# A two-layer graph network on one core: VectorE takes a block's logits before it makes one-hots

## The chip, the cores and the metric

The kernel runs on one core of a Trainium2 chip. The metric is the device time of one launch in microseconds (us). The engines are PE (matrix products), DVE (VectorE), ACT (ScalarE), POOL (GpSimd) and SP, which issues DMA transfers.

## The reference

There are N = 6250 nodes with D = 256 features, and 106250 edges sorted by their target (50000 drawn pairs in both directions and a loop at each node). Between a layer norm with ReLU and a residual addition stand two layers of this:

```python
logits = z @ envW[l] + envb[l]                       # 4 experts
weights = softmax(logits)
agg = scatter_mean(z[col], row, N)                   # mean over the incoming edges
combined = concatenate([agg, z], axis=-1)
outputs = einsum('nd,kdo->nko', combined, W[l]) + z[:, None, :]
z = relu(einsum('nk,nko->no', weights, outputs))
```

## The kernel before

The nodes are cut into 49 blocks of 128. Blocks are aggregated in two ways.

- **Sparse blocks** (33): their edges come in units of 256. POOL gathers the source rows of a unit with two indirect DMAs (line 720) into a ring of 12 units. DVE makes the one-hot matrices of the targets by comparison (`compare`, line 871: 128 x 512 for two units, 128 x 256 for one). PE multiplies one-hots and rows (lines 1257 and 1262), after a wait for the one-hots ahead of units 0, 1, 3, 5 and 7 (`s_ohset`). In this data every sparse block has 9 or 10 units. `compare_first` makes the one-hots of units 0 to 2, `compare_next` those of 3 to 9, and `compare_rest` loops over any beyond.
- **Dense blocks** (16): a matrix of edge counts is multiplied with all of z, which is held on chip. ACT turns the counts into floats, stage by stage (line 1057), and PE multiplies each stage (lines 1295 and 1297). The counts are made in layer 0, from window keys on DVE (lines 911 and 914), and stored.

Each layer has a prologue and 16 rounds of three **slots**, k = 0, 1, 2. A slot finishes one block and aggregates the next. It begins with PE's `logits_of` (line 1316). For the block that it finishes, DVE adds the bias (line 936) and takes the negative maximum (938), ACT takes exponentials (1111), DVE makes the weights (942, 943), and PE makes the experts' products (1328), which DVE combines under these weights (948). For the block that it aggregates, DVE reads z (`keep_z`, line 922), PE transposes it (`turn_z`, 1231), ACT copies it (1094), and with that the next slot's `logits_of` can start; the mean (931) goes the same way (`turn_mean`, then ACT's line 1098). In slot k = 0 a sparse block is aggregated and in k = 1 a dense one, with units 0 to 7 of the following sparse block between the stages; k = 2 adds the rest of that block. Layer 1 writes its result in line 964; layer 0 splits its result in two parts (969, 971).

The order of instructions on each engine is the order in which the program is written; nothing reorders it. Engines wait for each other by semaphores (`take`, line 101). `units_of` reads a block's first and last unit from a table, the plan, into registers of the engine's sequencer (line 677, a TENSOR_LOAD and some register operations); `dense_no` (674) does the same for a dense block's number. SP only loads the gather indices and rows here. On PE, `unit` takes the units in rising order, and in slot k = 0 `turn_z` follows the last unit.

## Time and profile before

| | |
|---|---|
| median of 3 runs | 2421.15 us (2412.19 to 2439.7) |
| profiled execution, its span | 2427.2 us, 2425.4 us |
| busy share of the span | PE 74%, POOL 49%, DVE 37%, ACT 24% |
| mean granted clock of PE | 0.896 |
| `compare`, 128 x 512 and 128 x 256 | 264 of 686 ns, 132 of 426 ns |
| slot k = 0, layer 0 | 17.5 to 20.2 us, most 18.3 |
| slot k = 0, layer 1, with 12 gathers issued in it | 21.84, 21.86, 22.33 us |
| the same with 14 or 15 | ten slots, 24.57 to 25.24 us |
| the same with 16 or 17 | 28.70 and 27.47 us (and the first round's, 29.38) |
| unit 5 on PE in that slot, after its start | 9.5 us in six rounds, 10.3 to 10.6 in nine |
| PE's wait for z_in, slot k = 0, layer 0 | 1.07 to 1.24 us in six rounds, 1.58 to 1.72 in nine, none in the first |
| end of the weights to unit 5, dense slots | 3.00 to 3.26 us |

A slot is counted from the start of its `logits_of` to that of the next. In the timelines a bracket tells how long the engine was idle before the instruction and what ended that: an instruction of another engine, its own sequencer at a wait ("DVEq L101") or "issue", when no wait is recorded. Loads of the plan, branches and register work run on the sequencer and appear as such idle time.

### The profile page before, as it was taken

What the parts mean: (1) busy time and instruction counts of PE and PEld (TensorE: products, weight loads), DVE (VectorE), ACT (ScalarE), POOL (GpSimd) and SP (SyncE); (2) the same over time, 40 slices, a digit from 0 to 9 for tenths busy, and PEclk for the clock granted to TensorE, in tenths of its full rate; (3) what the DMA queues carried; (4) which work ended last, traced back from release to release, by engine and by line L of the source; (5) the groups of instructions that cost most, each with busy time, mean ns of one, the idle gap of its engine ahead of it and who ended that gap; (6) DMA issues with size and microseconds to landing.
All of it is one profiled execution on the core that took longest, in us unless ns stands there. A gap on an engine that the chain in (4) does not pass through costs nothing. (4 is left out here: it accounts for less than half of the span.)

```text
span 2425.4 us, 35831 instructions
## 1 busy us (share of the span) xinstructions
PE 1790.3 (74%) x8534; PEld 1228.9 (51%) x8535; DVE 888.9 (37%) x2017; ACT 575.7 (24%) x1254; POOL 1196.2 (49%) x1193
## 2 busy tenths in 40 slices
PE   2157777787777777786777287887878878788788
PEld 2035554455554445554554155555556555555555
DVE  6644334443434443434443022332323333223332
ACT  3212322232232322322323011111111111111121
POOL 4654354543545454555442655554444544555453
PEclk9989888898998998989899588898898989899899
DMA  6854454544554454554446855555555555555554
GB/s 215 261 151 139 135 162 129 151 115 141 160 152 144 147 144 129 161 156 144 143 131 206 325 166 164 165 161 162 167 165 158 176 157 169 169 162 167 151 170 117
DMA packets 160202, 393.34 MB, mean 162 GB/s; under 512 B 36989, under 2 KB 61080, under 8 KB 160180
## 3 DMA queue, kind: packets, MB, share of 16 engines
q0 software_dynamic: 92544, 302.70, 43.4%
q10 hardware_dynamic: 33000, 59.36, 6.8%
q1 hardware_dynamic: 34636, 31.01, 4.1%
q8 instruction: 11, 0.18, 0.0%
q14 instruction: 11, 0.09, 0.0%
HBM read 347.61 MB, written 45.37 MB: 162 GB/s over the span
## 5 line engine op out<-in xcount | busy, mean ns | idle before, releaser
L720 POOL DMA_INDIRECT ring<-zp_dram,gather_idx x1152 | 1151.1, 999 | 1154.0 <-PE agg_ps L1262 516.8
L1295 PE MATMUL agg_ps<-zp,stage 128*128 128x258 f32 x1568 | 508.5, 353 | 207.2 <-PEq L101 129.2
L1257 PE MATMUL agg_ps<-ring,onehot 128*128 x1248 | 422.5, 364 | 107.8 <-PEq L101 62.1
L1295 PEld LDWEIGHTS agg_ps<-zp,stage 128*128 128x128 f32 x1568 | 343.4, 219 | 308.2 <-issue 306.2
L1328 PE MATMUL mix_ps<-w_sb,turned_z 128*128 128x512 f32 x784 | 441.2, 668 | 8.7 <-issue 4.4
L1297 PE MATMUL agg_ps<-zp,stage 128*128 128x256 f32 x1568 | 441.2, 309 | 0.0
L1328 PE MATMUL mix_ps<-w_sb,turned_m 128*128 128x512 f32 x784 | 414.6, 634 | 1.8 <-PEq L101 1.0
L1057 ACT ACTIVATE stage<-counts_sb 128x512 fp32r<-128x512 uint8 (+1 forms) x416 | 244.9, 603 | 675.7 <-ACTq L101 636.5
L1297 PEld LDWEIGHTS agg_ps<-zp,stage 128*128 128x128 f32 x1568 | 343.5, 219 | 33.8 <-issue 33.7
L1262 PE MATMUL agg_ps<-ring,onehot 128*128 x1248 | 341.9, 298 | 15.2 <-issue 14.7
L1257 PEld LDWEIGHTS agg_ps<-ring,onehot 128*128 128x128 f32 x1248 | 252.6, 202 | 174.3 <-issue 172.6
L1262 PEld LDWEIGHTS agg_ps<-ring,onehot 128*128 128x128 f32 x1248 | 253.1, 203 | 61.8 <-issue 61.7
L948 DVE SCALAR_TENSOR_TENSOR mix<-mix_ps,wts,mix 128x256 f32<-128x256 f32 x392 | 188.9, 482 | 225.3 <-DVEq L101 159.8
L871 DVE TENSOR_TENSOR onehot<-nodes,dst_t 128x512 fp32r<-128x512 f32 (+1 forms) x396 | 216.0, 600 | 121.6 <-issue 103.6
L1328 PEld LDWEIGHTS mix_ps<-w_sb,turned_z 128*128 128x128 f32 x784 | 140.9, 211 | 63.7 <-issue 62.7
L1328 PEld LDWEIGHTS mix_ps<-w_sb,turned_m 128*128 128x128 f32 x784 | 135.6, 202 | 61.1 <-issue 60.1
L1069 ACT ACTIVATE counts_sb<-win_ps 128x490 uint8<-128x490 f32 x199 | 119.6, 601 | 110.4 <-ACTq L101 108.7
L922 DVE TENSOR_TENSOR z_in<-zp 128x256 f32 (+1 forms) x98 | 41.5, 424 | 272.6 <-issue 142.6
L942 DVE RECIPROCAL rsum<-ex 128x1 f32<-128x1 f32 x98 | 15.8, 161 | 323.3 <-DVEq L101 155.5
L1094 ACT ACTIVATE turned_z<-turn_ps 128x256 f32<-128x256 f32 x98 | 37.5, 383 | 403.9 <-ACTq L101 359.4
L1231 PE MATMUL turn_ps<-ident,z_in 128*128 128x128 f32 x196 | 42.7, 302 | 109.7 <-PEq L101 105.1
L931 DVE TENSOR_SCALAR mean<-agg_ps,rcnt 128x256 f32<-128x256 f32 x98 | 47.4, 484 | 198.3 <-DVEq L101 186.0
(156 smaller groups left out, 1030.2 us busy)
## 6 DMA issues: line engine op xcount, KB each, us to landing
ring<-zp_dram,gather_idx POOLq DMA_INDIRECT x1152
zp_dram<-zp SPq DMA_DIRECT2D x7, 1792.0 KB, 6.6
a_dram<-counts_sb ACTq DMA_DIRECT2D x16, 784.0 KB
zp_dram<-parts ACTq DMA_DIRECT2D x49, 256.0 KB
zp<-zp_dram SPq DMA_DIRECT2D x4, 1792.0 KB, 15.3
counts_sb<-a_dram ACTq DMA_DIRECT2D x17, 400.0 KB
parts<-in_x ACTq DMA_DIRECT2D x48, 128.0 KB
counts_sb<-a_dram ACTq DMA_DIRECT2D x16, 384.0 KB
```

The costliest lines, as they stand in the source:

```text
L720: pool.indirect_dma_start(out=ring[:, k, t, 0:2 * D].bitcast(F32), out_offset=None, in_=zp_dram[l], in_offset=bass.IndirectOffsetOnAxis(ap ...
L871: return nc.vector.tensor_tensor(onehot[:, place:place + units, :, :].rearrange("p u t n -> p (u t) n"), nodes[:].unsqueeze(1).to_broadcas ...
L931: nc.vector.tensor_scalar(mean[:], agg_ps[:, bank, 0:D], rcnt[:, bass.ds(blk, 1)], None, ALU.mult).then_inc(s_mean, 1)
L948: ins = nc.vector.scalar_tensor_tensor(out=mix[:], in0=mix_ps[i][:, k * D:(k + 1) * D], scalar=wts[:, i * (K // 2) + k:i * (K // 2) + k + ...
L1057: nc.scalar.activation(stage[:, g % 2, 0:n, :], counts_sb[:, g * STAGE:g * STAGE + n, :], ACT.Copy).then_inc(s_staged, 1)
L1069: nc.scalar.activation(counts_sb[:, :, at:at + 2 * WIN].rearrange("p c (v n) -> p c v n", n=WIN), two, ACT.Copy).then_inc(s_evac, 1)
L1231: mm = pe.transpose(turn_ps[:, 0, c, :], z_in[:, c * P:(c + 1) * P], ident[:])
L1257: mm = pe.matmul(agg_ps[:, bank, 0:D + 2], onehot[:, place, t, :], rows[:, :, D:2 * D + 2], start=place == 0 and t == 0, stop=True, skip_g ...
L1262: mm = pe.matmul(agg_ps[:, bank, 0:D], onehot[:, place, t, :], rows[:, :, 0:D], start=False, stop=True, skip_group_check=True)
L1295: pe.matmul(agg_ps[:, bank, 0:D + 2], stage[:, g % 2, i, :], zp[:, c, D:2 * D + 2], start=c == 0, stop=True, skip_group_check=True)
L1297: mm = pe.matmul(agg_ps[:, bank, 0:D], stage[:, g % 2, i, :], zp[:, c, 0:D], start=False, stop=True, skip_group_check=True)
L1328: mm = pe.matmul(mix_ps[i][:, :], (turned_z, turned_m)[what][:, c, :], w[:, i * HALF:(i + 1) * HALF], start=what == 0 and c == 0, stop=wha ...
```

## The change

DVE's part of a slot is written in another order. It takes the logits first. The one-hots of the next units are made in two pieces: units 3 and 4 behind the logits, units 5 to 9 behind the softmax weights. Each piece loads the plan by itself. The loop `compare_rest` moves behind the first half of the combination. The prologue calls both pieces one after the other. No other engine's program changes.

```diff
--- before.py
+++ after.py
@@ -891,15 +891,17 @@
                         compare(lo, 0).then_inc(s_ohset[0], 1)
                         compare(lo + 1, 1, 2).then_inc(s_ohset[1], 1)
 
-                    def compare_next(blk):
+                    def compare_next(blk, half):
 
                         lo, hi = units_of(dve, blk)
-                        compare(lo + 3, 3, 2).then_inc(s_ohset[2], 1)
-                        compare(lo + 5, 5, 2).then_inc(s_ohset[3], 1)
-                        compare(lo + 9, 9)
-                        compare(lo + 7, 7, 2).then_inc(s_ohset[4], 1)
-                        dve.reg_mov(others_from, lo + PLACES)
-                        dve.reg_mov(others_to, hi)
+                        if half == 0:
+                            compare(lo + 3, 3, 2).then_inc(s_ohset[2], 1)
+                        else:
+                            compare(lo + 5, 5, 2).then_inc(s_ohset[3], 1)
+                            compare(lo + 9, 9)
+                            compare(lo + 7, 7, 2).then_inc(s_ohset[4], 1)
+                            dve.reg_mov(others_from, lo + PLACES)
+                            dve.reg_mov(others_to, hi)
 
                     def window_keys(dn, g, i):
 
@@ -975,7 +977,8 @@
                         first = l == 0
                         zero = dve.snap(rounds * 0)
                         compare_first(sparse_block(dve, zero, 0))
-                        compare_next(sparse_block(dve, zero, 0))
+                        compare_next(sparse_block(dve, zero, 0), 0)
+                        compare_next(sparse_block(dve, zero, 0), 1)
                         if not first:
                             dve.wait_ge(s_zload[0], 16)
                         keep_z(0)
@@ -995,16 +998,16 @@
                             dn1 = dense_no(dve, r + 1)
                             for k in range(ORDER):
                                 build = first and k in GROUP_AT
+                                take_logits(l)
                                 if k != DENSE_AT + 1:
-                                    compare_next(sparse_block(dve, r, k + 1 if k <= DENSE_AT else k))
-                                if k != DENSE_AT:
-                                    compare_rest()
-                                take_logits(l)
+                                    compare_next(sparse_block(dve, r, k + 1), 0)
                                 if build:
                                     g = GROUP_AT[k]
                                     of = dn1 if k > DENSE_AT else dn
                                     window_keys(of, g, 0)
                                 take_weights()
+                                if k != DENSE_AT + 1:
+                                    compare_next(sparse_block(dve, r, k + 1), 1)
                                 if first and k:
                                     split()
                                 if build:
@@ -1015,6 +1018,8 @@
                                 take(dve, s_zs)
                                 keep_z(block_of(dve, r, dn, k + 1))
                                 combine_half(0)
+                                if k != DENSE_AT:
+                                    compare_rest()
                                 take_mean(l, block_of(dve, r, dn, k + 1), bank_of(k))
                                 if first and k == DENSE_AT:
                                     dve.sem_inc(s_zused, 1)
```

On DVE, in slot k = 0 of layer 0, the rows ran so before (L677 is the load of the plan, L871 a comparison, L936 and L938 the logits and their maximum, L911 and L914 window keys, L942 and L943 the weights, L922 z_in):

```order
L677 TENSOR_LOAD plan
...
L871 TENSOR_TENSOR onehot<-nodes,dst_t 128x512
...
L871 TENSOR_TENSOR onehot<-nodes,dst_t 128x512
...
L871 TENSOR_TENSOR onehot<-nodes,dst_t 128x256
...
L871 TENSOR_TENSOR onehot<-nodes,dst_t 128x512
...
L936 TENSOR_TENSOR logits<-lg_ps,bias 128x4
L938 TENSOR_REDUCE negmax<-logits 128x1
...
L911 TENSOR_TENSOR win_lo<-lo,lo_w 128x512
...
L914 TENSOR_TENSOR win_key<-key,key_w 128x980
L942 RECIPROCAL rsum<-ex 128x1
L943 TENSOR_SCALAR wts<-ex,rsum 128x5
...
L922 TENSOR_TENSOR z_in<-zp 128x256
```

and with the change, where lines behind 904 stand two or more further down:

```order
L938 TENSOR_TENSOR logits<-lg_ps,bias 128x4
L940 TENSOR_REDUCE negmax<-logits 128x1
...
L677 TENSOR_LOAD plan
...
L871 TENSOR_TENSOR onehot<-nodes,dst_t 128x512
...
L913 TENSOR_TENSOR win_lo<-lo,lo_w 128x512
...
L916 TENSOR_TENSOR win_key<-key,key_w 128x980
L944 RECIPROCAL rsum<-ex 128x1
L945 TENSOR_SCALAR wts<-ex,rsum 128x5
L677 TENSOR_LOAD plan
...
L871 TENSOR_TENSOR onehot<-nodes,dst_t 128x512
...
L871 TENSOR_TENSOR onehot<-nodes,dst_t 128x256
...
L871 TENSOR_TENSOR onehot<-nodes,dst_t 128x512
```

The logits have moved ahead of the plan's load and of all comparisons; one comparison stands between them and the first window keys, and three, behind a second load, between the weights and what follows them.

On DVE, in the dense slot k = 1 of layer 0, which in layer 1 is the same but for the split in the last row, the rows before were:

```order
L677 TENSOR_LOAD plan
...
L871 TENSOR_TENSOR onehot<-nodes,dst_t 128x512
...
L871 TENSOR_TENSOR onehot<-nodes,dst_t 128x512
...
L871 TENSOR_TENSOR onehot<-nodes,dst_t 128x256
...
L871 TENSOR_TENSOR onehot<-nodes,dst_t 128x512
...
L936 TENSOR_TENSOR logits<-lg_ps,bias 128x4
L938 TENSOR_REDUCE negmax<-logits 128x1
L942 RECIPROCAL rsum<-ex 128x1
L943 TENSOR_SCALAR wts<-ex,rsum 128x5
L969 TENSOR_SCALAR parts<-z_out 128x256
```

and with the change:

```order
L938 TENSOR_TENSOR logits<-lg_ps,bias 128x4
L940 TENSOR_REDUCE negmax<-logits 128x1
L677 TENSOR_LOAD plan
...
L871 TENSOR_TENSOR onehot<-nodes,dst_t 128x512
L944 RECIPROCAL rsum<-ex 128x1
L945 TENSOR_SCALAR wts<-ex,rsum 128x5
L677 TENSOR_LOAD plan
...
L871 TENSOR_TENSOR onehot<-nodes,dst_t 128x512
...
L871 TENSOR_TENSOR onehot<-nodes,dst_t 128x256
...
L871 TENSOR_TENSOR onehot<-nodes,dst_t 128x512
...
L971 TENSOR_SCALAR parts<-z_out 128x256
```

Here too three of the four comparisons, with a load of their own, have moved from ahead of the logits to behind the weights.

## Rows read from the trace of the kernel before

**Rows 1.** Busy us by stretch: both layers' rounds; columns as the first row names them.

```profile
core 0: us, PE busy (x) PEld busy (x) DVE busy (x) ACT busy (x) POOL busy (x), PEclk, DMA share, GB/s
156.60:1322.90 1166.30, 889.00 (x4349) 606.48 (x4349) 489.69 (x1019) 333.97 (x719) 562.68 (x536) 0.90 0.49 144
1378.80:2412.70 1033.90, 834.73 (x3932) 577.23 (x3933) 299.44 (x750) 192.63 (x448) 518.65 (x545) 0.90 0.56 164
```

**Rows 2.** Timeline of DVE, layer 1, slot k = 0 from 1711.52: start, duration, instruction.

```profile
1715.23 0.43 DVE L964 SCALAR_TENSOR_TENSOR z_out<-mix,parts 128x256 f32<-128x256 f32 x1 [0.47 <-DVEq L101]
1718.06 2.29 DVE L871 TENSOR_TENSOR onehot<-nodes,dst_t 128x512 fp32r<-128x512 f32 x4 [2.41 <-issue]
1720.27 0.15 DVE L936 TENSOR_TENSOR logits<-lg_ps,bias 128x4 f32<-128x4 f32 x1
...
1721.79 0.23 DVE L943 TENSOR_SCALAR wts<-ex,rsum 128x5 f32<-128x5 f32 x1 [0.16 <-issue]
1723.07 0.43 DVE L922 TENSOR_TENSOR z_in<-zp 128x256 f32 x1 [1.05 <-issue]
```

**Rows 3.** Timeline of PE, the same slot: first matmuls of units 3 and 5.

```profile
1719.27 0.38 PE L1257 MATMUL agg_ps<-ring,onehot 128*128 x1 [2.65 <-PEq L101]
...
1721.04 0.68 PE L1257 MATMUL agg_ps<-ring,onehot 128*128 x1
```

**Rows 4.** Timeline of ACT, the same slot.

```profile
1719.24 0.38 ACT L1098 ACTIVATE turned_m<-turn_ps 128x256 f32<-128x256 f32 x1 [8.77 <-issue]
1720.94 0.30 ACT L1111 ACTIVATE ex<-logits,negmax 128x4 f32<-128x4 f32 x1 [1.31 <-issue]
```

**Rows 5.** Timeline of PE, two slots k = 0 of layer 1: logits, unit 8, next logits.

```profile
1581.91 0.51 PE L1316 MATMUL lg_ps<-envw_sb,turned_z 128*128 128x4 f32 x4
...
1595.85 0.38 PE L1257 MATMUL agg_ps<-ring,onehot 128*128 x1 [1.20 <-issue]
...
1603.75 0.47 PE L1316 MATMUL lg_ps<-envw_sb,turned_z 128*128 128x4 f32 x3 [0.63 <-PEq L101]
...
2093.65 0.50 PE L1316 MATMUL lg_ps<-envw_sb,turned_z 128*128 128x4 f32 x4
...
2106.00 0.36 PE L1257 MATMUL agg_ps<-ring,onehot 128*128 x1
...
2118.22 0.98 PE L1316 MATMUL lg_ps<-envw_sb,turned_z 128*128 128x4 f32 x4 [6.55 <-PEq L101]
```

**Rows 6.** Busy us in 3 us near the second slot's end; columns as in rows 1.

```profile
2114.00:2117.00 3.00, 0.00 (x0) 0.00 (x0) 0.00 (x0) 0.00 (x0) 1.72 (x2) 0.50 0.51 145
```

**Rows 7.** Timeline of POOL, the same two slots: the last gather of each.

```profile
1599.67 0.94 POOL L720 DMA_INDIRECT ring<-zp_dram,gather_idx  x1 [0.30 <-issue]
...
2115.08 0.95 POOL L720 DMA_INDIRECT ring<-zp_dram,gather_idx  x1 [0.30 <-issue]
```

**Rows 8.** Timeline of DVE, layer 0, slot k = 0 from 1031.59.

```profile
1041.14 0.23 DVE L943 TENSOR_SCALAR wts<-ex,rsum 128x5 f32<-128x5 f32 x1 [0.16 <-DVEq L101]
...
1044.64 0.42 DVE L922 TENSOR_TENSOR z_in<-zp 128x256 f32 x1
```

**Rows 9.** Timeline of PE, that slot and the dense one after it.

```profile
1039.44 0.68 PE L1257 MATMUL agg_ps<-ring,onehot 128*128 x1
...
1045.21 0.41 PE L1231 MATMUL turn_ps<-ident,z_in 128*128 128x128 f32 x2 [1.58 <-PEq L101]
...
1062.35 0.36 PE L1295 MATMUL agg_ps<-zp,stage 128*128 128x258 f32 x1 [4.12 <-PEq L101]
```

**Rows 10.** Timeline of ACT, the dense slot from 1049.90.

```profile
1061.58 1.15 ACT L1057 ACTIVATE stage<-counts_sb 128x512 fp32r<-128x512 uint8 x2 [8.30 <-ACTq L101]
```

**Rows 11.** Line 677 on DVE's sequencer, 1716.9 to 1719: durations min/median/max, starts.

```profile
L677 DVEq FUSED_REGOPS  x2: 82/136/190, 1717.1 to 1717.5; - x2
```

**Rows 12.** Timeline of DVE, layer 1, dense slot from 2118.22.

```profile
2131.73 0.46 DVE L943 TENSOR_SCALAR wts<-ex,rsum 128x5 f32<-128x5 f32 x1 [0.16 <-DVEq L101]
```

**Rows 13.** Timeline of PE, the same dense slot: unit 5.

```profile
2135.19 0.29 PE L1257 MATMUL agg_ps<-ring,onehot 128*128 x1
```

**Rows 14.** Timeline of POOL, layer 0, slot k = 0 from 1031.59.

```profile
1042.03 1.41 POOL L720 DMA_INDIRECT ring<-zp_dram,gather_idx  x1 [0.30 <-POOLq L101]
```

## The prediction

> **What bounds the kernel now.** I first read the busy time by layer [rows 1]. No engine fills either layer: of the 1166.3 us of layer 0's rounds PE is busy 889.0 us and DVE 489.7, of the 1033.9 us of layer 1's PE 834.7 and DVE 299.4, and the DMA share is only 0.49 and 0.56. So a change of order counts only where a wait that it moves ends a slot. The change touches slots k = 0 and k = 1 of both layers, 64 slots, and I read one of each kind engine by engine.
>
> In slot k = 0 of layer 1, DVE ends the result at 1715.65, idles 2.41 us (the round's jump and three loads of the plan by its sequencer), makes four compares in 2.29 us, and only then takes the logits, at 1720.27 [rows 2]. PE waits 2.65 us for the first of these compares, at unit 3 [rows 3]: its only large wait on DVE there, and the change does not shorten it. ACT ends its copy of the turned mean at 1719.62, but gets the logits' maximum so late that it starts the exponentials at 1720.94 [rows 4]. That is the 1.3 us which the new order frees.
>
> What ends this slot is something else. One slot of this kind starts at 1581.91, has unit 8 at 1595.85 (13.94 later) and ends at 1603.75: 21.84 long. Another starts at 2093.65, has unit 8 earlier, at 2106.00 (12.35 later), and is 24.57 long [rows 5]. PE's progress through the units does not set the length. Near its end the second has 3 us in which PE, DVE and ACT all do nothing while the DMA engines move 145 GB/s [rows 6]. The first slot issues 12 gathers on POOL, the last at 1599.67; the second 14, the last at 2115.08 [rows 7]. Two gathers, one every 1.25 us (0.95 and a gap of 0.30), are 2.5 us, nearly all of the 2.73 by which the slots differ. Over the 15 later slots of this kind it is the same: 12 gathers in three slots of 21.8 to 22.3 us, 14 or 15 in ten of 24.6 to 25.2, 16 or 17 in two of 27.5 and 28.7. The burst starts behind unit 0, whose compare the change leaves alone. So I read the slot as set by its gathers; which wait ties PE to their end no row names.
>
> In slot k = 0 of layer 0, PE's last wait is 1.58 us for z_in [rows 9], which stands behind the window keys on DVE [rows 8]. In the slot after it PE waits 4.12 us, and ACT 8.30 us until 1061.58 [rows 9, 10], again behind a burst of gathers: room for what the slot before hands on late.
>
> **The change, term by term.** Times to come are estimates from the rows named.
>
> *The third plan load leaves the logits' path.* Its first step is at 1717.1 and the compare follows at 1718.06, so 0.97 us [rows 2, 11]. Logits come at about 1717.2 instead of 1720.27, and the maximum ends at 1717.7.
>
> *First compare behind the logits.* Its load starts once the maximum is issued, at 1717.55, so it begins at about 1718.55 instead of 1718.06: unit 3 is 0.5 us later in 15 rounds of layer 1.
>
> *Weights earlier.* The exponentials move from 1720.94 to about 1719.5, bound by the mean's copy, and the weights from 1721.79 to 1720.4. Nothing picks up these 1.4 us, since z_in now stands behind three more compares.
>
> *Three compares behind the weights, with a second plan load.* 1720.4 + 0.97 = 1721.37 for the compare of units 5 and 6. A compare of two units takes 0.7, and PE starts 0.51 after its end (1719.27 against 1718.06 + 0.70 [rows 2, 3]), so unit 5 starts at 1722.55 instead of 1721.04: +1.5 us. That holds in six rounds; in nine PE reaches unit 5 by itself 0.9 later, at its lower clock, and loses about 0.65. All three compares end by 1723.0, so z_in stays at 1723.0 to 1723.1. If all of it passed on, layer 1 would lose 6 x 1.5 + 9 x 0.65 = 14.9 us. I count 0, because the gathers end the slot; without that cover the 14.9 would show.
>
> *The same in layer 0.* Three compares fewer stand before the weights, 2.29 - 0.70 = 1.6 us: they move from 1041.14 to 1039.55. The compares then run from 1040.5 to 1042.15, the second keys after them (3.27 us, from the end of the weights at 1041.37 to z_in at 1044.64 [rows 8]) and z_in comes at 1045.3, 0.7 later. Unit 5 moves from 1039.44 to 1041.7. Those 2.25 us use up PE's wait for z_in, so turn_z is 0.7 later in nine rounds; in six, where that wait was only 1.1 to 1.25, it is 1.1 later. If passed on: 9 x 0.7 + 6 x 1.1 = 12.9 us. The next slot's waits of 4.12 and 8.30 us take it: 0.
>
> *Dense slots (32).* Their exponentials stand behind ACT's stage fills, so taking the logits first gains nothing. The weights end at 2132.19 and unit 5 starts at 2135.19, 3.00 later, the least of all 32 [rows 12, 13]. Its compare now needs 0.97 of loading from 2131.75 on, 0.69, and 0.51 to PE: 2133.9. So 1.25 us are spare, and z_in has many microseconds of idle DVE before it: 0.
>
> *The loop for units beyond ten* has no unit in this data. What moves is the branch past it, under 0.3 us of sequencer in 64 slots, to a place beside waits for the mean: 0, bounds -1 to +5.
>
> *Prologues.* One more plan load in each layer, 0.97 each, layer 1's beside the reload of z: +1 to +2 us.
>
> *The neighbour on POOL.* Beside window keys in layer 0 a gather instruction took 1.41 us [rows 14], against 0.94 to 0.95 alone. About 0.5 us more compare time now falls into a layer 0 burst. One gather delayed by those 0.47 us in each of 16 rounds would be 7.5 us; bounds 0 and 7.5. I take +1, near the lower, because a compare is 0.7 us long where the keys beside that row fill 3.27 us. The Trainium skill ("SBUF — State Buffer", Who interferes with whom) says that GpSimd and VectorE share a port pair under an exclusive lock. By that rule the whole overlap would be lost, 0.5 x 16 = +8 us, and the sum below +10; the 1.41 us row shows a delay of 0.47 in a stretch that DVE's keys fill, so well short of the whole.
>
> **Sum:** 0 for the covered terms, +2 for prologues and POOL. The profiled execution took 2427.2 us and the median of the runs is 2421.15, 6 lower. I put the +2 on the median: 2423. A measurement tells about 1% (24 us) from no change here.
>
> **Rivals.**
> (a) *The gathers do not cover.* PE's delays reach the ends of the slots: 14.9 + 12.9 = +27.8, 2449 us; half would be 2435. For it: turn_z follows the units in PE's program order. Against: the two slots of rows 5. It decides if k = 0 slots with equal numbers of gathers become 0.7 to 1.5 us longer. Chance 0.16, of which 0.10 beyond 1%.
> (b) *A pair of gathers changes slots.* If the late units let only 12 start in the ten slots that have 14 or 15, 10 x 2.73 = 27 us go: 2394. Against it, those gathers then have to run later. If two more came in instead, the same upwards: 2448. Chances 0.09 (0.07 beyond 1%) and 0.06 (0.03 beyond).
> (c) *Dense slots lose their spare.* If the compare behind the weights comes 1 us later than the 1.25 us allow, 32 x 1 = +32: 2453. 0.04.
> (d) *The weights were the bound.* If a slot ended with its softmax, 1.4 x 15 and 1.6 x 16 would go: -47, 2374. Against: z_in, not the weights, is what PE waits for. 0.01.
> (e) *The forecast*, -9 to +11: 0.64.
>
> Faster by over 1%: 0.07 + 0.01 = 0.08. Slower: 0.10 + 0.03 + 0.04 = 0.17. Within: 0.75. The range 2402 to 2452 takes in (e), (a) and the upper half of (b). It leaves out (c), (d), the lower (b) and the edges that the runs' own spread (2412 to 2440) adds: nearly 0.2.
>
> **What would show it.** In layer 1's k = 0: logits 5.7 us into the slot instead of 8.75, a wait of 3.1 instead of 2.65 at unit 3, a new one at unit 5, z_in unmoved, lengths still going by the number of gathers. In layer 0: z_in 0.7 later, turn_z 0.7 to 1.1 later, and the dense slot after it shorter by as much. In the dense slots, no wait at unit 5. I am wrong if k = 0 slots of layer 1 grow with equal numbers of gathers, if the dense slots of layer 0 keep their lengths, or if PE waits at unit 5 of a dense slot.

## The result and the profile after

In ten runs of each on one chip the changed kernel took 2464.5 us (median; 2452.68 to 2478.9) and the kernel before 2433.36. The ratio is **1.0148, 95% interval 1.0107 to 1.0188**: slower, and above the top of the predicted range. The profiled execution took 2457.1 us, its span 2455.3, 29.9 more than before.

Two lines of the page of the profile, the busy times and the gathers' group (busy us, mean ns of one, idle us before them):

```profile
PE 1797.5 (73%) x8534; PEld 1239.7 (50%) x8535; DVE 891.2 (36%) x2017; ACT 571.1 (23%) x1254; POOL 1216.0 (50%) x1193
...
L720 POOL DMA_INDIRECT ring<-zp_dram,gather_idx x1152 | 1170.9, 1016 | 1163.2 <-PE agg_ps L1267 484.0
```

The same group stood at 1151.1 us, 999 ns each, before: the gathers became 19.8 us longer in sum. The rounds of both layers, which answer to [rows 1]:

```profile
146.80:1318.20 1171.40, 891.16 (x4348) 607.01 (x4349) 491.62 (x1019) 331.55 (x719) 576.18 (x540) 0.90 0.49 144
1374.90:2442.70 1067.80, 841.73 (x3934) 587.53 (x3934) 300.06 (x750) 190.44 (x448) 527.91 (x545) 0.89 0.55 159
```

The rounds begin 9.8 us earlier; layer 0's take 5.1 more, layer 1's 33.9 more, what lies between and behind them 0.7: 29.9. No engine of layer 1 has 34 us more work; PE has 7. The 33.9 divide into 10.0 in the first pair of slots k = 0 and 1 (44.48 + 31.09 against 29.38 + 36.17), 24.6 in the 15 pairs after it (379.8 + 467.1 against 369.8 + 452.5), and about -1 in k = 2.

One of those slots, layer 1's k = 0 from 1590.14. DVE:

```profile
1595.98 0.16 DVE L938 TENSOR_TENSOR logits<-lg_ps,bias 128x4 f32<-128x4 f32 x1 [1.54 <-DVEq L101]
...
1599.38 0.23 DVE L945 TENSOR_SCALAR wts<-ex,rsum 128x5 f32<-128x5 f32 x1 [0.16 <-issue]
1600.24 1.63 DVE L871 TENSOR_TENSOR onehot<-nodes,dst_t 128x512 fp32r<-128x512 f32 x3 [0.64 <-issue]
1601.79 0.42 DVE L924 TENSOR_TENSOR z_in<-zp 128x256 f32 x1
1614.13 0.48 DVE L950 SCALAR_TENSOR_TENSOR mix<-mix_ps,wts,mix 128x256 f32<-128x256 f32 x1 [11.92 <-DVEq L101]
```

PE, units 3 and 5, then the end; the row at 1607.02 holds the products of the first half, for which DVE waits:

```profile
1598.57 0.38 PE L1262 MATMUL agg_ps<-ring,onehot 128*128 x1 [3.17 <-PEq L101]
...
1601.44 0.98 PE L1262 MATMUL agg_ps<-ring,onehot 128*128 x1
...
1607.02 1.02 PE L1333 MATMUL mix_ps<-w_sb,turned_m 128*128 128x512 f32 x2
1608.27 0.41 PE L1236 MATMUL turn_ps<-ident,z_in 128*128 128x128 f32 x2 [0.22 <-issue]
1608.51 1.88 PE L1333 MATMUL mix_ps<-w_sb,turned_m 128*128 128x512 f32 x4
1614.83 0.98 PE L1321 MATMUL lg_ps<-envw_sb,turned_z 128*128 128x4 f32 x4 [4.43 <-PEq L101]
```

ACT:

```profile
1614.15 0.38 ACT L1099 ACTIVATE turned_z<-turn_ps 128x256 f32<-128x256 f32 x1 [13.91 <-ACTq L101]
```

POOL, the last two gathers of a run of 14 (none further than 0.31 from the one before), and the first of the next run:

```profile
1609.60 0.94 POOL L720 DMA_INDIRECT ring<-zp_dram,gather_idx  x1 [0.30 <-issue]
1610.84 0.95 POOL L720 DMA_INDIRECT ring<-zp_dram,gather_idx  x1 [0.30 <-issue]
1614.72 0.94 POOL L720 DMA_INDIRECT ring<-zp_dram,gather_idx  x1 [2.93 <-POOLq L101]
```

The upper half of the slot runs nearly as forecast. Then PE ends the first half's products at 1608.04 and `turn_z` at 1608.68, and nobody takes them up. ACT copies the turned z at 1614.15, and DVE takes up those products at 1614.13: 5.5 and 6.1 us later. Both come 2.3 us after the end of the run's last gather (1611.79). Nothing else that they need is under way: ACT and DVE only wait for PE here.

The trace also has the times at which semaphores change. The four that PE raises at the end of this slot, behind matmuls that end between 1608.04 and 1610.39, change one after the other between 1614.00 and 1614.13, some 0.04 us apart, and ACT and DVE react to theirs within 0.03 us. So the signals themselves are late, not the engines that wait for them. **PE's signals arrive late, and arrive together, when POOL's run of gathers is over.** The run is not independent of them, though: it ends because POOL too waits for PE, for a freed unit, and that semaphore changes just ahead of the four, at 1613.92.

Before, it was already so. In the slot of [rows 5] that starts at 2093.65, whose idle stretch [rows 6] shows, PE, ACT and DVE did this:

```profile
2107.77 1.02 PE L1328 MATMUL mix_ps<-w_sb,turned_m 128*128 128x512 f32 x2
2109.55 0.41 PE L1231 MATMUL turn_ps<-ident,z_in 128*128 128x128 f32 x2 [0.76 <-issue]
2109.80 1.88 PE L1328 MATMUL mix_ps<-w_sb,turned_m 128*128 128x512 f32 x4
...
2117.55 0.38 ACT L1094 ACTIVATE turned_z<-turn_ps 128x256 f32<-128x256 f32 x1 [12.76 <-ACTq L101]
...
2117.53 0.48 DVE L948 SCALAR_TENSOR_TENSOR mix<-mix_ps,wts,mix 128x256 f32<-128x256 f32 x1 [11.90 <-DVEq L101]
```

`turn_z` ends at 2109.96 and is copied 7.6 us later; the first half's products end at 2108.79 and are taken up 8.7 us later. Here too the semaphores of PE change together, between 2117.40 and 2117.52. A copy that is not held up follows in 0.12 us, so the time beyond that is a measure of the delay in each slot:

| slots k = 0 of layer 1, first round left out | before | after |
|---|---|---|
| copy of z, us into the slot | seven at 21.2 to 22.2, six at 23.9 to 24.0, 26.8, 28.0 | thirteen at 23.9 to 24.2, 26.9, 28.0 |
| copies not delayed (0.12 us) | 4 | 0 |
| delay in sum over all 16 slots (the first round's share) | 52.6 us (1.5) | 94.0 us (14.6) |
| sum of the 15 slots | 369.8 us | 379.8 us |
| sum of the 15 dense slots behind them | 452.5 us | 467.1 us |

So the seven copies that used to follow the 12th gather of a slot now follow the 14th. The dense slots pay for it too: behind the four undelayed copies they had taken 27.3 to 28.8 us, behind the others 30.95 on average; now all take 30.6 to 31.7. Two windows of before, behind an undelayed and a delayed copy, and one of after (columns as in [rows 1]):

```profile
1544.17:1572.83 28.66, 25.71 (x156) 20.96 (x155) 7.04 (x18) 7.93 (x16) 16.37 (x18) 0.94 0.60 167
...
2118.22:2149.60 31.38, 28.21 (x154) 22.82 (x155) 8.47 (x20) 8.65 (x18) 14.87 (x16) 0.85 0.46 128
```

```profile
2136.25:2167.36 31.11, 27.90 (x154) 22.74 (x155) 8.45 (x20) 8.56 (x18) 15.23 (x16) 0.86 0.47 128
```

PE is busy 2.2 to 2.5 us longer at a mean granted clock of 0.85 or 0.86 instead of 0.94, and DVE has two more operations, those that the late signal had pushed over. That the delay causes the lower clock is a reading, not shown.

Four of the seven slots say more. They are the four with undelayed copies, 24.67, 25.24, 24.79 and 25.15 us long, and the table of the kernel before counts them under 14 or 15 gathers. In the one from 1519.50 POOL's run ended with its 12th gather; the 13th starts when the copy is about to. PE, ACT, POOL:

```profile
1540.48 0.66 PE L1231 MATMUL turn_ps<-ident,z_in 128*128 128x128 f32 x2 [0.26 <-PEq L101]
1540.93 3.40 PE L1328 MATMUL mix_ps<-w_sb,turned_m 128*128 128x512 f32 x4
1544.17 0.51 PE L1316 MATMUL lg_ps<-envw_sb,turned_z 128*128 128x4 f32 x4
```

```profile
1541.26 0.38 ACT L1094 ACTIVATE turned_z<-turn_ps 128x256 f32<-128x256 f32 x1 [10.62 <-ACTq L101]
```

```profile
1541.12 0.94 POOL L720 DMA_INDIRECT ring<-zp_dram,gather_idx  x1 [2.89 <-POOLq L101]
```

PE works without a break from `turn_z` to the next logits, in this slot and in the other three. PE's own work ended these slots, not their gathers.

The prologue lost a delay that looks the same. Before, PE and DVE stood still there:

```profile
141.56 0.49 PE L1451 MATMUL agg_ps<-ident 128*128 128x128 f32 x2 [0.56 <-issue]
...
151.96 0.57 PE L1308 MATMUL win_ps<-win_key,win_lo 128*128 128x245 bf16 x2 [9.23 <-PEq L101]
...
150.95 0.16 DVE L929 TENSOR_SCALAR cnt<-agg_ps 128x1 f32<-128x1 f32 x1 [14.25 <-DVEq L101]
```

and after, DVE starts 0.4 us behind the same product:

```profile
140.05 0.63 PE L1456 MATMUL agg_ps<-ident 128*128 128x128 f32 x2
...
141.09 0.16 DVE L931 TENSOR_SCALAR cnt<-agg_ps 128x1 f32<-128x1 f32 x1
```

### The profile page after: what moved, and what is told of

It is laid out like the page before. It is cut to its first block and busy times, and to the rows that moved or that the text cites. A ratio compares the mean times of both kernels' runs of the same rounds, so it can differ in the third digit from the quotient of the medians.

```text
span 2455.3 us, 36061 instructions
## 1 busy us (share of the span) xinstructions
PE 1797.5 (73%) x8534; PEld 1239.7 (50%) x8535; DVE 891.2 (36%) x2017; ACT 571.1 (23%) x1254; POOL 1216.0 (50%) x1193
## 3 DMA queue, kind: packets, MB, share of 16 engines
q0 software_dynamic: 92544, 302.70, 42.9%
## 5 line engine op out<-in xcount | busy, mean ns | idle before, releaser
L720 POOL DMA_INDIRECT ring<-zp_dram,gather_idx x1152 | 1170.9, 1016 | 1163.2 <-PE agg_ps L1267 484.0
L1300 PEld LDWEIGHTS agg_ps<-zp,stage 128*128 128x128 f32 x1568 | 348.6, 222 | 316.1 <-issue 315.1
L1333 PE MATMUL mix_ps<-w_sb,turned_z 128*128 128x512 f32 x784 | 447.2, 676 | 3.6 <-issue 3.4
L1333 PE MATMUL mix_ps<-w_sb,turned_m 128*128 128x512 f32 x784 | 405.1, 621 | 1.1 <-PEq L101 0.2
L1302 PEld LDWEIGHTS agg_ps<-zp,stage 128*128 128x128 f32 x1568 | 348.0, 222 | 33.2 <-issue 33.1
L1262 PEld LDWEIGHTS agg_ps<-ring,onehot 128*128 128x128 f32 x1248 | 257.0, 206 | 203.5 <-issue 202.7
L1267 PEld LDWEIGHTS agg_ps<-ring,onehot 128*128 128x128 f32 x1248 | 258.1, 207 | 46.5 <-issue 46.3
L871 DVE TENSOR_TENSOR onehot<-nodes,dst_t 128x512 fp32r<-128x512 f32 (+1 forms) x396 | 221.7, 601 | 123.9 <-issue 104.9
L944 DVE RECIPROCAL rsum<-ex 128x1 f32<-128x1 f32 x98 | 15.8, 161 | 386.4 <-issue 221.5
L1321 PEld LDWEIGHTS lg_ps<-envw_sb,turned_z 128*128 128x128 f32 x392 | 61.5, 211 | 147.2 <-issue 147.2
L1321 PE MATMUL lg_ps<-envw_sb,turned_z 128*128 128x4 f32 x392 | 59.0, 256 | 101.7 <-PEq L101 92.9
## 6 DMA issues: line engine op xcount, KB each, us to landing
zp<-zp_dram SPq DMA_DIRECT2D x4, 1792.0 KB, 14.9
```

The lines of the kernel that those rows point to most:

```text
L720: pool.indirect_dma_start(out=ring[:, k, t, 0:2 * D].bitcast(F32), out_offset=None, in_=zp_dram[l], in_offset=bass.IndirectOffsetOnAxis(ap ...
L871: return nc.vector.tensor_tensor(onehot[:, place:place + units, :, :].rearrange("p u t n -> p (u t) n"), nodes[:].unsqueeze(1).to_broadcas ...
L1262: mm = pe.matmul(agg_ps[:, bank, 0:D + 2], onehot[:, place, t, :], rows[:, :, D:2 * D + 2], start=place == 0 and t == 0, stop=True, skip_g ...
L1267: mm = pe.matmul(agg_ps[:, bank, 0:D], onehot[:, place, t, :], rows[:, :, 0:D], start=False, stop=True, skip_group_check=True)
L1300: pe.matmul(agg_ps[:, bank, 0:D + 2], stage[:, g % 2, i, :], zp[:, c, D:2 * D + 2], start=c == 0, stop=True, skip_group_check=True)
L1302: mm = pe.matmul(agg_ps[:, bank, 0:D], stage[:, g % 2, i, :], zp[:, c, 0:D], start=False, stop=True, skip_group_check=True)
```

## Experiments

All ratios are against the kernel before in the same batch, that is, among the runs taken in turn with it on one chip. That kernel took 2433 to 2444 us (medians) in the first two batches and 2487 to 2499 in the other four, while the changed one took 2451 and 2465 in the two batches that have it; a ratio is read with that in mind. The columns are: median, ratio with its interval, and from one profile each the sums of 16 slots (layer and k) and the delay of the copy of z in layer 1's k = 0, as defined above.

| run | us | ratio [95%] | L0 k0 | L0 k1 | L1 k0 | L1 k1 | delay |
|---|---|---|---|---|---|---|---|
| before (first profile) | 2433.4 | 1 | 298 | 597 | 399 | 489 | 52.6 |
| after | 2464.5 | 1.0148 [1.0107, 1.0188] | 296 | 602 | 424 | 498 | 94.0 |
| x1_only_l1k0 | 2436.4 | 0.9956 [0.992, 0.9992] | 299 | 599 | 413 | 482 | 54.6 |
| x2_all_but_l1k0 | 2461.3 | 1.0078 [1.0046, 1.011] | 313 | 600 | 403 | 506 | 79.5 |
| x3_logits_first | 2490.5 | 1.0185 [1.0142, 1.0228] | 307 | 610 | 426 | 501 | 115.9 |
| x4_split_only | 2454.4 | 1.0045 [1.0011, 1.0079] | 298 | 613 | 403 | 496 | 29.4 |
| p1_prologue_only | 2468.1 | 0.988 [0.984, 0.9921] | 300 | 616 | 402 | 499 | 22.1 |
| p2_dense_only | 2497.9 | 0.9983 [0.9946, 1.0021] | 371 | 601 | 390 | 489 | 17.7 |
| p3_l0k0_only | 2448.7 | 0.9804 [0.976, 0.9848] | 301 | 605 | 397 | 501 | 20.8 |
| p4_rest_moved_only | 2502.4 | 1.0037 [1.0006, 1.0068] | 353 | 607 | 404 | 496 | 16.7 |
| after_again | 2451.2 | 0.9821 [0.9771, 0.9871] | 303 | 611 | 417 | 484 | 28.0 |
| p3_again | 2442.3 | 0.9795 [0.976, 0.9831] | 303 | 607 | 391 | 508 | 26.6 |
| light_before | 2505.3 | 1.0043 [1.0006, 1.008] | 341 | 603 | 401 | 497 | 36.9 |
| light_after | 2461.8 | 0.988 [0.9835, 0.9925] | 296 | 602 | 414 | 486 | 39.7 |
| flow2_before | 2406.7 | 0.97 [0.9653, 0.9748] | 327 | 578 | 281 | 568 | 0.1 |
| flow2_after | 2380.3 | 0.9568 [0.9516, 0.962] | 305 | 597 | 296 | 550 | 0.9 |
| flow2_all_but_l1k0 | 2385.3 | 0.956 [0.9499, 0.962] | 305 | 609 | 279 | 565 | 1.5 |
| flow3_all_but_l1k0 | 2476.3 | 0.9956 [0.9924, 0.9987] | 297 | 615 | 415 | 510 | 39.7 |
| one_before | 1999.6 | 0.8034 [0.7998, 0.807] | 304 | 415 | 280.5 | 396.8 | 0.0 |
| one_after | 1999.2 | 0.8045 [0.8009, 0.8081] | 296 | 404 | 293.6 | 404.2 | 11.8 |

**Which slot carries the loss.** A condition chooses the order for each slot; `None` makes all four comparisons at once. The second piece and `compare_rest` follow the same condition, and x1 has the old prologue. Cut to the main lines, against the changed kernel:

```diff
+moved = l == 1 and k == 0              # x1_only_l1k0
+moved = not (l == 1 and k == 0)        # x2_all_but_l1k0
+if not moved and k != DENSE_AT + 1:
+    compare_next(sparse_block(dve, r, k + 1), None)
...
 take_logits(l)
-if k != DENSE_AT + 1:
+if moved and k != DENSE_AT + 1:
     compare_next(sparse_block(dve, r, k + 1), 0)
```

> The new order in slot k = 0 of layer 1 alone; all other slots and the prologue as before. Theory A (the later units 3 and 5 in that slot bunch PE's work so that the slot always ends behind 14 gathers, at about 24.7 us, and the dense slot behind it starts at PE's lower clock): nearly the whole loss, +20 to +40 us, ratio 1.008 to 1.016, T with few slots k = 0 under 24 us. Theory B (a dense slot waits for the comparisons behind its weights): 0 +- 8. Theory C (DVE's moved comparisons slow the gathers of layer 0 on POOL): 0 +- 8.

> The new order everywhere but in slot k = 0 of layer 1. Theory A: -5 to +8 us, ratio within 0.4% of 1, and layer 1's slots k = 0 of several lengths again, 21.8 and 24.6. Theory B: the whole loss, about +30. Theory C: +15 to +30, with the mean of a gather instruction up from 999 to about 1016 ns.

x1 gained 0.4%, the other parts lost 0.8%. The theory that the late units of layer 1's k = 0 carry the loss falls. The two do not add up to the 1.5% either: the parts act on each other, or the batches differ. Layer 1's dense slots grew in x2, 489 to 506. In x1 the sum of its own slots grew from 399 to 413, 9 us of it in the first round.

**Which half of the edit.** x3 takes the logits first and makes all four comparisons directly behind them, in one piece, in the prologue too; x4 keeps units 3 and 4 ahead of the logits and the other three behind the weights. The lines that differ:

```diff
+compare_next(sparse_block(dve, r, k + 1), 0)       # x4_split_only: ahead
 take_logits(l)
-compare_next(sparse_block(dve, r, k + 1), 0)
+compare_next(sparse_block(dve, r, k + 1), None)    # x3_logits_first, without the second piece
```

> Logits first and compare_rest moved, but all four comparisons directly behind the logits with one load of the plan; nothing behind the weights. In layer 1's slot k = 0 unit 3 is then late as in the change, unit 5 is not. Theory A with unit 5 as the cause: within 8 us of before. Theory A with unit 3 as the cause: +20 to +35. Theory B: 0. Theory C: below half of the loss.

> The comparison of units 3 and 4 ahead of the logits as before, the other three behind the weights with a second load. Unit 3 is then on time in layer 1's slot k = 0, unit 5 late by more than in the change (the weights come later), about 12.3 us into the slot. Theory A with unit 5 as the cause: the loss or more, +25 to +45; with unit 3 as the cause: 0 +- 8. Theory B: +30 or more. Theory C: about the loss.

x3 is the slowest of the batch, has the largest delay, and its L1 k0 is as long as the change's, with no unit 5 to 9 behind the weights. So neither the split nor a late unit 5 is needed for a loss. Unit 3 is as late in x3 as with the change, 8.4 us into the slot; but it is nearly as late in x1 (8.3), which did not lose. x4 adds 0.45%.

**The remaining parts, one by one.**

```diff
+moved = False               # p1_prologue_only: the prologue's two calls alone
+moved = k == DENSE_AT       # p2_dense_only
+moved = l == 0 and k == 0   # p3_l0k0_only
```

p4 moves only `compare_rest`, which has no unit here.

> Only the prologues call the comparisons in two pieces, with a second plan load; every slot as before. The three kernels with such a prologue began layer 0's rounds at 146.7 to 146.9 us, those without at 156 to 157. Theory D1 (the loss comes from layer 0's slot k = 0): -10 to 0 us, the earlier start kept or given back. Theory D2 (from the dense slots): the same. Theory D3 (an earlier start only puts the rounds against the gathers in a worse phase): +10 to +20.

> The new order in the 32 dense slots alone. D2 (comparisons behind the weights, late in a dense slot, lengthen the stretches in which PE, DVE and ACT all stand still): +12 to +25 us, ratio 1.005 to 1.010. D1 and D3: 0 +- 8.

> The new order in layer 0's slot k = 0 alone. D1 (units 5 to 9 two microseconds later, z_in and turn_z 0.2 to 0.7 later, passed on to the dense slot behind): +10 to +20 us. D2 and D3: 0 +- 8.

> Only compare_rest (a test and a taken branch, no comparison in this data) moves from ahead of the logits to behind the first half of the combination, in k = 0 and k = 2. All theories: 0 +- 8 us. If it costs over 12 us, its branch in front of the mean is a cause that none of them has.

The dense slots' edit is worth nothing (0.9983), and p1's prologue alone gains 1.2%, which no theory had. The greater surprise is p3: 2% **faster**, the move in layer 0's k = 0 alone. Where that slot keeps the old order and the prologue too, its 16 slots took 371 us here in p2 and 353 in p4, not 298. In p2 the slot from 467.70, 30.69 long, shows why; PE, then ACT, then the 18th gather of an unbroken run from 471.60:

```profile
481.33 0.41 PE L1240 MATMUL turn_ps<-ident,z_in 128*128 128x128 f32 x2 [0.62 <-PEq L101]
482.06 1.03 PE L1337 MATMUL mix_ps<-w_sb,turned_m 128*128 128x512 f32 x2
489.13 1.92 PE L1337 MATMUL mix_ps<-w_sb,turned_m 128*128 128x512 f32 x2
498.39 0.78 PE L1325 MATMUL lg_ps<-envw_sb,turned_z 128*128 128x4 f32 x3
```

```profile
484.93 0.38 ACT L1103 ACTIVATE turned_z<-turn_ps 128x256 f32<-128x256 f32 x1 [6.81 <-ACTq L101]
```

```profile
494.51 0.95 POOL L720 DMA_INDIRECT ring<-zp_dram,gather_idx  x1 [0.30 <-issue]
```

The copy comes 3.2 us after `turn_z`, and the whole end of the slot is stretched with the run. With the new order this sum was 296 to 313 us in every kernel measured. It was also short in p1, where only the prologue is split, so the order within the slot is not the only thing that decides it. No profile of the unchanged kernel was taken at its 2490 us; that this slot is what it loses then is inferred from p2, p4 and light_before, which keep the slot as it was. With the slower level goes a lower granted clock, 0.88 on average over the runs against 0.89; whether that is a cause or a consequence is not shown either.

**The change again, and half the bytes.** after_again repeats the change beside this slower level of the kernel before, p3_again repeats p3. The light kernels gather half of each row, with as many gathers; they leave out the low parts of z, and the rows fetched are not those of the sources:

```diff
-out=ring[:, k, t, 0:2 * D], in_=zp_dram[l],
+out=ring[:, k, t, 0:D], in_=zp_dram[l].rearrange("n (h d) -> (n h) d", h=2),
```

> The changed kernel once more, beside before on one chip. The same kernel before took 2443 us beside the first four runs and 2498 beside the next four, with layer 0's slots k = 0 of 18.3 us in the one and up to 30 in the other. Theory E (signals from PE are held up while the queue of gathers is deep, and whether that happens hangs on small shifts, which differ from chip to chip): ratio anywhere between 0.975 and 1.02; above 1.01 where before takes under 2445 us, below 0.99 where before takes over 2480. Theory F (the change costs work of its own): 1.010 to 1.019 again, whatever before takes.

> The new order in layer 0's slot k = 0 alone, once more. Theory E: within 0.5% of before where before takes under 2445 us (its slots there are short already), 0.975 to 0.985 where before takes over 2480. Theory F (this slot's order is better by itself): 0.98 in both.

> Before, but every gather fetches rows of half the length (the low parts of the gathered rows are left out, and the rows are not the right ones), so the DMA queue of the gathers is half as deep. Theory E: the stretches in which PE, DVE and ACT all stand still shrink from 240 us to under 80, slots k = 0 of layer 1 end about when PE is done with them, 17 to 19 us, and the kernel takes 2180 to 2300 us. If the stalls do not come from the gathers' queue: within 2% of before.

> The changed kernel with the same half-length gathers. Theory E: within 0.5% of light_before (no stalls left to shift), or slower by at most the delays of units 3 and 5 that nothing covers then, +10 to +28 us. Theory F: 1.5% slower than light_before, +33 us.

The change is now 1.8% *faster*, at nearly the same time of its own. p3_again repeats p3's 2% (0.9795), again beside the slower level, so what it is worth beside the faster one is not known. And bytes don't matter. The gathers' queue in light_before (packets, MB, share of 16 engines) moves half of what it moved, at 21.1% instead of 43.4%, and the time is the same:

```profile
q0 software_dynamic: 55680, 151.71, 21.1%
```

That leaves the gathers themselves: that POOL issues them one behind another, or how many are under way at once. No run separates these two, as the limit below changes both.

**Fewer gathers in one run.** A semaphore lets POOL issue gathers for a unit only when an earlier unit has landed, so that no more than two (flow3: three) are under way. Not a row is left out.

```diff
+s_flow = sem("units_allowed")
 take(pool, s_free[l])
+take(pool, s_flow)
+sp.sem_inc(s_flow, 2)
 sp.sem_inc(s_landed, 1)
+sp.sem_inc(s_flow, 1)
```

The kernels one_before and one_after issue one gather for each unit instead of two and leave half of each unit's rows out:

```diff
-for t in range(UT):
+for t in range(1):
```

> Before, but POOL issues the gathers of a unit only when at most one earlier unit has not landed yet, so that it no longer issues 12 to 18 gathers without a pause. Theory G (PE's signals to DVE, ACT and POOL arrive late while POOL issues gathers back to back, and come through some 2.3 us after such a run ends): runs of at most 4 to 6 gathers, the late signals gone, slots k = 0 of layer 1 of 17 to 20 us, the whole 2% to 8% faster than before. If the delay hangs on neither the runs nor the gathers in flight: within 1% of before, or slower if the gathers then land too late.

> The changed kernel with the same limit on POOL. Theory G: as fast as flow2_before within 0.5%, or slower by the delays of units 3 and 5 which nothing covers any more, up to +1% (28 us). Theory F (the change costs work of its own): 1% to 2% slower than flow2_before.

> Before with one gather for each unit instead of two (the second half of each unit's rows is left out). Half as many gathers, each as long as ever. Theory G: runs half as long, late signals mostly gone, 5% to 12% faster than before. If the gathers have no part in the delay: within 1%.

> The changed kernel with one gather for each unit. Theory G: within 1% of one_before, on the slow side if PE's later units now count (+5 to +28 us). Theory F: 1.5% slower than one_before.

> The limit on POOL of flow2_before and flow2_after, with the new order everywhere but in slot k = 0 of layer 1. Without long runs of gathers that slot no longer hides its later units: its 16 slots took 281 us in flow2_before and 296 in flow2_after. Theory G: those 14 us come back, 0.4% to 0.8% faster than flow2_after, so 0.948 to 0.953 of before. If the slot's 14 us are regained elsewhere anyway: the same as flow2_after, 0.957.

> The same order with two units that may be in flight beside the one being issued, so runs of up to some 6 to 8 gathers. Theory G, with signals held up only in runs of seven or more: between flow2_all_but_l1k0 and before, nearer to the former, 0.95 to 0.97 of before. If any limit does the same: equal to flow2_all_but_l1k0.

With a limit of two units the delay in layer 1's k = 0 is gone (0.1 and 0.9 us) and the time falls by 3.0 and 4.3%; runs of eight and more gathers (gaps under 0.45 us) fall from 59 to 5 and from 56 to 11. In flow2_after, the slot from 1636.12; PE, ACT, POOL:

```profile
1651.61 0.38 PE L1241 MATMUL turn_ps<-ident,z_in 128*128 128x128 f32 x2
```

```profile
1652.11 0.38 ACT L1104 ACTIVATE turned_z<-turn_ps 128x256 f32<-128x256 f32 x1 [6.16 <-ACTq L101]
```

```profile
1644.01 0.94 POOL L722 DMA_INDIRECT ring<-zp_dram,gather_idx  x1 [0.30 <-issue]
1646.32 1.15 POOL L722 DMA_INDIRECT ring<-zp_dram,gather_idx  x1 [1.37 <-issue]
1647.78 0.97 POOL L722 DMA_INDIRECT ring<-zp_dram,gather_idx  x1 [0.30 <-issue]
1649.96 0.94 POOL L722 DMA_INDIRECT ring<-zp_dram,gather_idx  x1 [1.22 <-POOLq L101]
1651.21 0.94 POOL L722 DMA_INDIRECT ring<-zp_dram,gather_idx  x1 [0.30 <-issue]
```

The copy follows in 0.12 us, with a gather under way up to 1652.15 and gaps of 1.2 to 1.4 us between the pairs ahead of it. The slot is 17.4 long. A limit of three leaves 47 runs of eight and more, a delay of 39.7 us and hardly a gain (0.9956); 0.95 to 0.97 was expected. Part of the gathers moves into the dense slots, which grow (489 to 568, 498 to 550); the net is what the ratio says. With the limit the changed order is no loss: flow2_after gains 1.1% on flow2_before, most of it in layer 0's k = 0 (327 to 305), and equals flow2_all_but_l1k0. The one kernels agree with each other (0.8034, 0.8045); they are 20% faster where 5% to 12% was expected, so half the gathers save more than the delays of this one slot.

The delay is not gone everywhere. Measured in the same way, the copies of layer 1's dense slots are 18.9 us late in sum in flow2_before and 26.0 in flow2_after (12.2 and 8.5 without the limit). One of them, in the slot of flow2_after from 1717.78, is 4.7 us late though POOL issued only groups of four, two and two gathers around it, with 0.9 and 0.6 us between them. Over the whole kernel 136 of 670 of PE's semaphore increments come over 1 us late in flow2_before and 65 of 620 in flow2_after, against 147 of 677 before and 112 of 672 with the change. So a long unbroken run is not the whole condition; what the limit surely did is to take the delay out of layer 1's k = 0.

flow2_after is faster than both kernels, 2380.3 us against 2486.5 for the kernel before beside it and the 2451 and 2465 of the change in other batches.

The theory has limits. The delay column does not rank kernels by time: after_again has only 28.0 us of it and the length of the change. There the hold-up sits on PE itself, which stops between the matmuls of the last units, in the slot from 1994.40; the last row is of the register work of PE's sequencer for line 1267, from 2009 to 2014 (durations min/median/max in ns, starts):

```profile
2010.49 0.35 PE L1262 MATMUL agg_ps<-ring,onehot 128*128 x1 [1.10 <-issue]
...
2013.32 0.55 PE L1267 MATMUL agg_ps<-ring,onehot 128*128 x1 [0.83 <-issue]
```

```profile
L1267 PEldq FUSED_REGOPS  x3: 698/704/727, 2009.7 to 2013.3; - x3
```

These register operations fill most of the two stops. In the rounds of the kernel before their median on PE is 0.046 us, but 67 of 2716 take over 0.5 us, 61 of them in or behind the seventh or a later gather of a run; after_again has 64, light_before 87, flow2_before none and flow2_after 6. On ACT no such operation takes over 0.5 us in any of these. So PE's sequencer is slowed at such times, and not its signals alone.

What about the gathers holds PE up stays open. The loading of instructions can hardly be it: their two queues moved 22 packets in the whole execution. Why the kernel before has two levels of time stays open too. The level does not go with the chip: both were seen on the same one.

## Why the prediction was wrong

**The step that failed** is in the terms of layer 1's k = 0: "I count 0, because the gathers end the slot", which rests on "So I read the slot as set by its gathers". Two things are wrong with it.

The number of gathers is not given. How many units POOL issues in one run depends on when it learns that PE has freed units, and those signals can be late themselves. Here seven slots went from a copy at 21.2 to 22.2 us to one at 23.9 or later.

And the gathers did not end every slot. I counted the gathers issued in a slot, not those of the run that its copy waited for. In four of the ten slots with 14 or 15 the run had 12, the copy was not delayed and PE's own work ended the slot. There nothing covered a later unit.

The runs put 24.6 us of loss in the place of that 0, in the 15 pairs of slots: 10.0 in k = 0 and 14.6 in the dense slots behind. Rival (b) in its upward half, "if two more came in instead", has this mechanism; I gave it 0.06. That its +27 us is near 24.6 is luck: it meant slots k = 0 alone, and they lost 10.0. What these 24.6 us come from is not shown part by part: x1, with this slot's edit alone, did not lose, and beside the slower level of the kernel before the whole change is 1.8% faster. Its sign hangs on that level, whose cause is open.

- *Logits and weights.* Nearly right: logits at 5.84 us into the slot (forecast 5.7), weights at 9.24 instead of 10.27 [rows 2], 1.0 us earlier for a forecast of 1.4, and nothing picked them up.
- *Unit 3* starts at 8.43 instead of 7.75 [rows 3]: +0.68 for a forecast of +0.5. *Unit 5* at 11.30, where I had 11.03. *z_in* unmoved, 11.65 and 11.55: right.
- *The 14.9 us if uncovered.* Where the signals are not held up, the slot does pay them: without the first round its 15 slots take 253.0 us in flow2_before, 268.8 in flow2_after (+15.8), and 253.0 again in flow2_all_but_l1k0, which keeps the old order there. Rival (a)'s term for layer 1 was sized rightly. The totals of the flow2 kernels do not show it: flow2_after is the faster of the first two and equal to the third. The one kernels have +13.1 over 16 slots, but one_after also has 11.8 us of delay there.
- *Layer 0's k = 0.* z_in about 0.2 later and not 0.7, turn_z 0.1 to 0.6 and not 0.7 to 1.1; the slots stayed equal (298, 296). The weights came 2.0 us earlier, not 1.6 (they end 7.77 us into the slot instead of 9.78), which is most of the difference for z_in; so the 12.9 us did not arise. The worth of this part is elsewhere: the slot does not fall into the long form of 341 to 371 us. I had no row that showed that form.
- *Dense slots.* PE does not wait at unit 5, and p2 shows no cost: the 0 was right. That they would grow in layer 1 for another reason was not in the sum.
- *Prologues.* Forecast +1 to +2, measured -9.8 at the start of the rounds: the stall that had stood there looks like one of the same delays. Five kernels with the split prologue start their rounds at 146.7 to 147.2, but light_after at 161.3; and with the old prologue p3, p3_again and p4 start at 147.8 to 151.2. So this gain is not sure, and it does not need the split.
- *POOL.* I took +1 where the gathers grew by 19.8 us, 11.2 of it in layer 0 (576 gathers, 1.046 to 1.065 us each). The Trainium skill ("SBUF — State Buffer", Who interferes with whom) speaks of an exclusive lock on the port pair that GpSimd and VectorE share, but holds an operation with two SBUF inputs, such as a comparison, to be in the way of GpSimd's reads only; so the +8 that I worked out by it went further than the rule. That it is nearer to layer 0's 11.2 than my +1 shows no lock: layer 1's gathers grew by 8.6 as well, and the slots k = 0 of layer 0 did not grow.

## What to carry to other kernels

A wait that no row explains (all engines idle, then two of them released in the same 0.02 us) is the thing to settle before costing any edit: measure from the producer's end to the consumer's start, and look at what a third engine stopped doing just then. If a slot's length seems to follow the number of transfers that one engine issues in a row, count those that it waited for and not those that fall into it; their number is an outcome, not a given. A limit on units under way is worth trying before any reordering; here it gave 3 to 4%. Time a change beside its baseline more than once: the baseline itself had two levels some 2% apart, as large as the effect.

## What the runs showed of the hardware

- While POOL issues indirect gathers back to back (0.95 us, 0.30 apart), what PE hands to ACT and DVE can be taken up late: by 5.5 and 6.1 us in the slot shown, by up to 11.8 us before and 14.7 in the first round after. The semaphores themselves change late. Of PE's increments that the trace of before shows together with their wait, 147 of 677 come over 1 us after the matmul's end; of ACT's, none of 802.
- In the changed kernel 15 of 16 copies in layer 1's k = 0 came 2.2 to 2.7 us after the end of a run's last gather, before some came sooner (0.8 to 1.5). What ACT hands to DVE was not late: in the slot shown the weights' first step starts 0.15 us after ACT is done with the exponentials, amid the run.
- It does not go with bytes: with half of them (302.70 to 151.71 MB) delays of 36.9 and 39.7 us remained, and light_before took as long as before.
- With breaks of 1.2 to 1.4 us after every two gathers, in the slot of flow2_after shown, the copy followed in 0.12 us. In another slot of that kernel, with groups of four, two and two gathers 0.9 and 0.6 us apart, a copy came 4.7 us late.
- At such times register operations of PE's sequencer take over 0.5 us, mostly some 0.7, instead of 0.046 (median): 67 times in the rounds of before, never in flow2_before.
- A gather beside comparisons on DVE took 1.16 and 1.32 us in the slot shown, against 0.95 alone.
